# Graph attention with a layer norm on one core: the mask of the transposed scores, seeded by ScalarE in 16 of 32 tiles of a batch instead of 24

## The chip, the cores and the metric

The kernel runs on one core of a Trainium2 chip. The metric is the device time of one execution in microseconds (us); lower is better. Several executions are timed and their median is given. One execution is also recorded by the hardware profiler, and the rows below come from that one.

## The reference

```python
B, N, D, NH = 16, 512, 256, 8          # 16 graphs, 512 nodes, 256 features, 8 heads of 32
q, k, v = heads(x @ Wq), heads(x @ Wk), heads(x @ Wv)
scores = einsum('bhnd,bhmd->bhnm', q, k) / sqrt(32)
scores = where(adj.astype(bool)[:, None], scores, -inf)
attn = softmax(scores, axis=-1)
out = relu(merge(einsum('bhnm,bhmd->bhnd', attn, v))) @ Wo
return layernorm(x + out)               # over the last axis, eps 1e-5
```

Everything is float32, and `adj` is an int32 matrix of 512 by 512 for each of the 16 graphs.

## The kernel before

A graph (a batch here) has 32 score tiles of 128 by 512: two groups of four heads, and in each group four blocks of 128 rows times four heads. A tile has the number n from 0 to 31: `place(n)` splits it into the head group, the row block t and the head in the group. Each tile is computed twice by TensorE (PE). `scores` (L411) makes the tile S, into which VectorE (DVE) adds the mask and takes the row maximum (`maximum`, L665). `scores_transposed` (L428) makes the transposed tile S^T, now with the row maximum subtracted by one more row of the packed operand; it needs the transposed mask added as well, and ScalarE (ACT) takes its exponential (`probs`, L570) and writes it as `probs_t`. The products with V (`probs_times_v`, L444) and the row sums (L457) read `probs_t`; GpSimd (POOL) adds the tiles of a head for the row sums (L774).

The mask gets into S^T in two ways. For a tile whose number modulo 8 is in `SEEDED`, ACT copies the transposed mask (bfloat16) into the PSUM bank ahead of the product (`seed`, L580), and PE's product adds to what it finds there. For the other tiles PE makes the product with `start=True` and then adds the mask by a second product with an identity (L432). Before, `SEEDED` is (0, 1, 2, 3, 4, 5): 24 tiles of 32 are seeded. The S^T tiles go round three PSUM banks (`ST_BANKS`), so tile n uses the bank that tile n - 3 has left. A seed of tile n is given to ACT two tiles ahead (`AHEAD`): right behind the exponential of tile n - 2.

All engines run a program written out by hand, position by position. A batch's period has 32 positions. At position p, PE issues S^T tile p + 8 (the last eight positions already take tiles 0 to 7 of the next batch), then S tile p of the next batch, then what the table `EXTRA` lists there: products with V ("pv"), row sums ("den"), transposes ("x_t", "max_t", "mask_t"), projections ("qk", "v") and the output projection ("out"). ACT at the same position does the exponential of tile p + 8, the seed of tile p + 10 if there is one, and its own list `SCALAR_EXTRA`; DVE does the maximum of S tile p and `VECTOR_EXTRA`; POOL has `GPSIMD_EXTRA`. Every engine works its own list strictly in order and waits on semaphores. S goes round two banks, so S tile p waits until DVE has finished the maximum of tile p - 2 (`max_done`). A tile that is not seeded waits only for the exponential of tile n - 3 (`probs_ready`), a seeded one for its seed (`mask_seeded`). The row block "out" at position 4 needs a PSUM bank that DVE's `copy_x_lo` (L673) reads last, and that copy comes behind ACT's `copy_x_hi` (L586). DVE makes the masks (L688) between its maxima.

Batches 2 to 11 run in a hardware loop of two batches per turn; the others are written out. In the last batch PE has no S tiles and no projections of a next batch to compute.

Of the kernel before, what the change touches and what calls it, by code (L numbers as in the profile page):

```python
# [28 lines left out]
SLOTS = 4  # L29


SEEDED = (0, 1, 2, 3, 4, 5)
AHEAD = 2
ST_BANKS = 3
WARM_UP = 20
# [122 lines left out]
def graph_attention(nc, x, adj, wq, wk, wv, wo, out):  # L158
    with ExitStack() as ctx:
# [112 lines left out]
        def seeds_before(n):  # L272

            return sum(i % (2 * NT) in SEEDED for i in range(n))

# [543 lines left out]
```

## Time and profile before

| | us |
|---|---|
| median of three runs (795.16 to 801.64) | 796.65 |
| the profiled execution, its own time | 795.24 |
| its span from first to last instruction | 793.4 |
| PE busy | 729.0 (92%) |
| ACT busy | 629.4 (79%) |
| DVE busy | 573.9 (72%) |
| POOL busy | 537.4 (68%) |

The profile gives each instruction's start and duration. For PE the end of a product is modelled and the next one overlaps it, so what a product costs in a row of products is read from start to start. "PEld" is the loading of a product's weights, which runs beside the product ahead of it. Idle time of an engine matters only if PE, or whatever sets the end, has to wait for it.

### The profile page before, as it was taken

What the parts mean: (1) busy time and instruction counts of PE and PEld (TensorE: products, weight loads), DVE (VectorE), ACT (ScalarE), POOL (GpSimd) and SP (SyncE); (2) the same over time, 40 slices, a digit from 0 to 9 for tenths busy, and PEclk for the clock granted to TensorE, in tenths of its full rate; (3) what the DMA queues carried; (4) which work ended last, traced back from release to release, by engine and by line L of the source; (5) the groups of instructions that cost most, each with busy time, mean ns of one, the idle gap of its engine ahead of it and who ended that gap; (6) DMA issues with size and microseconds to landing.
All of it is one profiled execution on the core that took longest, in us unless ns stands there. A gap on an engine that the chain in (4) does not pass through costs nothing.

```text
span 793.4 us, 15044 instructions
## 1 busy us (share of the span) xinstructions
PE 729.0 (92%) x3963; PEld 436.0 (55%) x4024; DVE 573.9 (72%) x1477; ACT 629.4 (79%) x1220; POOL 537.4 (68%) x430
## 2 busy tenths in 40 slices
PE   6779999999998999899998999989999999999873
PEld 5444656565665556475555556656565655555422
DVE  3677687787876788677876878767787878787512
ACT  3248888979896998879797798968989897988871
POOL 4007768686976868588685868858685887869741
PEclk8779999999999999989999999999999999999996
DMA  6745544462636446244743635354362636350101
GB/s 204 167 117 123 121 123 119 131 150 93 158 84 173 93 142 150 81 119 93 193 99 119 151 98 144 98 148 120 120 159 93 149 93 173 81 134 0 54 28 53
DMA packets 63289, 94.15 MB, mean 119 GB/s; under 512 B 4768, under 2 KB 30368, under 8 KB 63232
## 3 DMA queue, kind: packets, MB, share of 16 engines
q1 hardware_dynamic: 62144, 92.49, 44.9%
q10 hardware_dynamic: 1088, 1.05, 0.4%
q8 instruction: 17, 0.28, 0.2%
q14 instruction: 40, 0.33, 0.1%
HBM read 34.60 MB, written 8.39 MB: 54 GB/s over the span
## 4 chain that ended last, share of the span: by engine, by line
PE 71%; issue 11%; DVE 9%; ACT 6%; DMA 1%; SPq 0%; DVEq 0%; ACTq 0%; POOL 0%; POOLq 0%
PE ps_st L428 14%; PE ps_s L411 14%; PE ps_pv L444 13%; PE ps_short L519 7%; PE ps_short L478 7%; PE ps_short L491 5%; PE ps_short L457 4%; DVE ps_s L665 3%; PE ps_short L467 2%; ACT probs_t L570 2%; PE ps_st L432 2%; ACT ps_st L580 1%; DVE row_max L665 1%; DVE mask L688 1%; PE ps_short L499 1%
## 5 line engine op out<-in xcount | busy, mean ns | idle before, releaser
L665 DVE CUSTOM_DVE_ANT_0 ps_s<-ps_s,mask 128x512 f32<-128x512 f32 x512 | 350.8, 700 | 144.4 <-PE ps_s L411 124.5
L570 ACT ACTIVATE probs_t<-ps_st 128x512 f32<-128x512 f32 x512 | 304.5, 606 | 95.0 <-PE ps_st L428 89.7
L774 POOL TENSOR_TENSOR probs_sum<-probs_sum,probs_t 128x512 f32<-128x512 f32 x248 | 319.1, 1317 | 5.8 <-ACT probs_t L570 1.2
L411 PE MATMUL ps_s<-k_pack,q_pack 96*128 96x512 f32 x512 | 231.3, 453 | 13.1 <-DVE row_max L665 12.5
L428 PE MATMUL ps_st<-q_pack,k_pack 97*128 97x512 f32 x512 | 231.0, 453 | 11.7 <-ACT ps_st L580 8.9
L580 ACT CAST ps_st<-mask_t 128x512 f32<-128x512 bf16 x384 | 231.1, 602 | 2.0
L774 POOL TENSOR_TENSOR probs_sum<-probs_t 128x512 f32<-128x512 f32 x124 | 154.6, 1277 | 55.8 <-ACT probs_t L570 55.8
L428 PEld LDWEIGHTS ps_st<-q_pack,k_pack 97*128 97x128 f32 x512 | 98.0, 192 | 106.6 <-issue 59.3
L785 POOL TENSOR_TENSOR attn_t<-attn_t,inv_t 128x512 f32<-128x512 f32 x32 | 40.8, 1276 | 150.7 <-DVE inv_t L706 143.3
L444 PE MATMUL ps_pv<-probs_t,v_sb 128*32 128x512 f32 x1024 | 130.6, 604 | 0.3 <-ACT probs_t L570 0.2
L411 PEld LDWEIGHTS ps_s<-k_pack,q_pack 96*128 96x128 f32 x512 | 101.0, 197 | 33.4 <-DVE row_max L665 22.2
L519 PE MATMUL ps_short<-w_o,attn_t 128*128 128x256 f32 x256 | 68.2, 403 | 8.1 <-DVE x_lo L673 4.5
L665 DVE DVE_READ_ACCUMULATOR2_ANT row_max<- 128x1 f32 x512 | 71.6, 140 | 0.0
L519 PEld LDWEIGHTS ps_short<-w_o,attn_t 128*128 128x128 f32 x256 | 50.5, 202 | 21.9 <-DVE x_lo L673 9.5
L688 DVE TENSOR_SCALAR mask<-adj_in 128x512 bf16<-128x512 int32 x64 | 56.9, 891 | 0.0
L620 ACT ACTIVATE y<-y,shift,rstd 128x256 f32<-128x256 f32 x64 | 38.5, 608 | 16.4 <-DVE shift L730 16.4
L444 PEld LDWEIGHTS ps_pv<-probs_t,v_sb 128*32 128x32 f32 x1024 | 23.5, 108 | 48.7 <-issue 34.9
L780 POOL TENSOR_TENSOR rstd<-var_eps,minus_half 128x4 f32<-128x4 f32 x16 | 16.3, 1018 | 37.0 <-DVE var_eps L726 36.8
L491 PE MATMUL ps_short<-w_hi_v,x_hi 128*128 128x256 f32 x128 | 36.2, 283 | 1.0 <-DVE x_lo L673 1.0
L491 PE MATMUL ps_short<-w_lo_v,x_hi 128*128 128x256 f32 x128 | 36.1, 282 | 0.0
L491 PE MATMUL ps_short<-w_hi_v,x_lo 128*128 128x256 f32 x128 | 36.0, 282 | 0.0
L609 ACT COPY mask_t<-ps_short 128x512 bf16<-128x512 bf16 x64 | 35.0, 616 | 0.0
(100 smaller groups left out, 808.9 us busy)
## 6 DMA issues: line engine op xcount, KB each, us to landing
adj_in<-in_adj SPq DMA_DIRECT2D x32, 512.0 KB, 4.1
q_pack<-hi_q SPq DMA_DIRECT2D x64, 256.0 KB, 4.1
k_pack<-hi_k SPq DMA_DIRECT2D x64, 256.0 KB, 4.8
q_pack<-lo_q SPq DMA_DIRECT2D x32, 256.0 KB, 3.7
k_pack<-lo_k SPq DMA_DIRECT2D x32, 256.0 KB, 5.8
y<-in_x SPq DMA_DIRECT2D x16, 512.0 KB, 3.5
out<-y SPq DMA_DIRECT2D x16, 512.0 KB, 3.0
x_in<-in_x SPq DMA_DIRECT2D x30, 256.0 KB, 2.7
```

The source lines that it names most:

```text
L411: pe.matmul(ps_s[n % 2][:, :], q_pack[b.parity][0:ROWS, g * HG + i, t * P:(t + 1) * P], k_pack[b.parity][0:ROWS, g * HG + i, :], start=Tru ...
L428: mm = pe.matmul(bank[:, :], k_pack[b.parity][0:ROWS + 1, g * HG + i, t * P:(t + 1) * P], q_pack[b.parity][0:ROWS + 1, g * HG + i, :], sta ...
L444: mm = pe.matmul(ps_pv[i * DK:(i + 1) * DK, :], v_sb[b.parity][:, t, h * DK:(h + 1) * DK], probs_t[:, slot_of(g, t), i, :], start=(t == 0) ...
L478: mm = pe.matmul(bank[:, :], w[n][:, k, cols], xt[b.parity][:, k, :], start=(k == 0 and i == 0), stop=(k == KT - 1 and i == 2))
L491: mm = pe.matmul(bank[:, i * D:(i + 1) * D], xt[b.parity][:, k, at], w["v"][:, k, :], start=(k == 0 and p == 0), stop=(k == KT - 1 and p = ...
L519: mm = pe.matmul(bank[:, i * D:(i + 1) * D], attn_t[g][:, t * P:(t + 1) * P], w_o[:, g, :], start=(g == 0), stop=(g == G - 1))
L570: act.activation(probs_t[:, slot_of(g, t), i, :], ps_st[n % ST_BANKS][:, :], ACT.Exp, scale=SCALE).then_inc(probs_ready, 1)
L580: act.copy(ps_st[n % ST_BANKS][:, :], mask_t[b.parity][:, place(n)[1], :]).then_inc(mask_seeded, 1)
L665: dve.tensor_tensor_reduce(ps_s[n % 2][:, :], ps_s[n % 2][:, :], mask[b.parity][:, t, :], 1.0, -3.0e38, ALU.add, ALU.max, row_max[b.parity ...
L688: dve.tensor_scalar(mask[b.parity][:, t, :], adj_in[:, t % 2, :], 0, MASKED, ALU.is_equal, ALU.mult).then_inc(mask_made, 1)
L774: ins = pool.tensor_tensor(probs_sum[g][:, i, :], so_far[:, i, :], probs_t[:, slot_of(g, t), i, :], ALU.add)
L785: pool.tensor_tensor(attn_t[g][:, :], attn_t[g][:, :], inv_t[:, :], ALU.mult).then_inc(attn_ready, 1)
```

## The change

```diff
-SEEDED = (0, 1, 2, 3, 4, 5)
+SEEDED = (0, 2, 4, 6)
```

Of eight tiles in a row, tiles 1, 3 and 5 lose their seed on ACT and get a mask product on PE, and tile 6 gets a seed and loses its mask product. Per batch 24 seeds become 16 and 8 mask products become 16.

On PE, in the part ahead of the loop, S^T tiles 1 and 2 of batch 1 and what stands behind them (`ps_st` is S^T, `ps_s` is S of the next batch, the number is the bank). Before:

```order
L444 MATMUL ps_pv<-probs_t,v_sb0 32x512 x8
L428 MATMUL ps_st1<-q_pack1,k_pack1 128x512
L411 MATMUL ps_s1<-k_pack1,q_pack1 128x512
L428 MATMUL ps_st2<-q_pack1,k_pack1 128x512
L411 MATMUL ps_s0<-k_pack1,q_pack1 128x512
```

and after:

```order
L444 MATMUL ps_pv<-probs_t,v_sb0 32x512 x8
L428 MATMUL ps_st1<-q_pack1,k_pack1 128x512
L432 MATMUL ps_st1<-mask_t1,ident_bf 128x512
L411 MATMUL ps_s1<-k_pack1,q_pack1 128x512
L428 MATMUL ps_st2<-q_pack1,k_pack1 128x512
L411 MATMUL ps_s0<-k_pack1,q_pack1 128x512
```

The mask product stands between tile 1 of S^T and the S tile of position 25, so that S tile and all behind it come later on PE.

On PE a little further, tiles 5, 6 and 7 (positions 29 to 31). Before:

```order
L428 MATMUL ps_st2<-q_pack1,k_pack1 128x512
L411 MATMUL ps_s1<-k_pack1,q_pack1 128x512
L428 MATMUL ps_st0<-q_pack1,k_pack1 128x512
L432 MATMUL ps_st0<-mask_t1,ident_bf 128x512
L411 MATMUL ps_s0<-k_pack1,q_pack1 128x512
```

and after:

```order
L428 MATMUL ps_st2<-q_pack1,k_pack1 128x512
L432 MATMUL ps_st2<-mask_t1,ident_bf 128x512
L411 MATMUL ps_s1<-k_pack1,q_pack1 128x512
L428 MATMUL ps_st0<-q_pack1,k_pack1 128x512
L411 MATMUL ps_s0<-k_pack1,q_pack1 128x512
```

The mask product of tile 6 has moved up to tile 5, ahead of the S tile of position 29; the S tile of position 30 follows tile 6 directly.

On ACT, the exponentials of tiles 1 to 6 of the same batch and the seeds between them. Before:

```order
L570 ACTIVATE probs_t<-ps_st1 128x512
L580 CAST ps_st0<-mask_t1 128x512
L570 ACTIVATE probs_t<-ps_st2 128x512
L580 CAST ps_st1<-mask_t1 128x512
L570 ACTIVATE probs_t<-ps_st0 128x512
L580 CAST ps_st2<-mask_t1 128x512
L570 ACTIVATE probs_t<-ps_st1 128x512
L593 CAST hi_q1<-ps_short0 128x512
L570 ACTIVATE probs_t<-ps_st2 128x512
L570 ACTIVATE probs_t<-ps_st0 128x512
```

and after:

```order
L570 ACTIVATE probs_t<-ps_st1 128x512
L570 ACTIVATE probs_t<-ps_st2 128x512
L580 CAST ps_st1<-mask_t1 128x512
L570 ACTIVATE probs_t<-ps_st0 128x512
L570 ACTIVATE probs_t<-ps_st1 128x512
L580 CAST ps_st0<-mask_t1 128x512
L593 CAST hi_q1<-ps_short0 128x512
L570 ACTIVATE probs_t<-ps_st2 128x512
L570 ACTIVATE probs_t<-ps_st0 128x512
```

Seeds of tiles 3 and 5 are gone, and a seed of tile 6 stands behind the exponential of tile 4, ahead of the copy of q.

## Rows read from the trace of the kernel before

**Rows 1.** The page, part 1: busy us, share of the span, instructions.

```profile
PE 729.0 (92%) x3963; PEld 436.0 (55%) x4024; DVE 573.9 (72%) x1477; ACT 629.4 (79%) x1220; POOL 537.4 (68%) x430
```

**Rows 2.** The page, part 4: the chain that ended last, shares of span.

```profile
PE 71%; issue 11%; DVE 9%; ACT 6%; DMA 1%; SPq 0%; DVEq 0%; ACTq 0%; POOL 0%; POOLq 0%
```

**Rows 3.** Windows, a middle batch and the last: PE, PEld, DVE, ACT, POOL busy, PEclk.

```profile
181.98:226.57 44.59, 43.40 (x246) 26.14 (x249) 35.70 (x93) 39.04 (x77) 34.15 (x28) 1.00 0.50 131
...
731.26:768.50 37.24, 30.61 (x147) 12.68 (x148) 13.60 (x36) 31.54 (x62) 26.21 (x22) 0.95 0.09 30
```

**Rows 4.** Waits of PE from 181.98 to 226.57 us: total, times, longest.

```profile
PE ps_s L411 <- DVE row_max L665: 0.6, 1, 0.6
PE ps_short L519 <- DVE x_lo L673: 0.5, 1, 0.5
```

**Rows 5.** Waits of PE from 731.26 to 771 us, the last batch.

```profile
PE ps_st L428 <- ACT ps_st L580: 6.2, 10, 1.3
```

**Rows 6.** Groups by line, whole span: count, busy us, mean ns, idle before.

```profile
L580 ACT CAST ps_st<-mask_t 128x512 f32<-128x512 bf16 x384 | 231.1, 602 | 2.0
...
L411 PEld LDWEIGHTS ps_s<-k_pack,q_pack 96*128 96x128 f32 x512 | 101.0, 197 | 33.4 <-DVE row_max L665 22.2 <-issue 2.1
...
L432 PEld LDWEIGHTS ps_st<-mask_t,ident_bf 128*128 128x128 bf16 x128 | 12.4, 97 | 33.5 <-issue 33.5
```

**Rows 7.** Waits for ACT's seeds, whole span: total, times, longest.

```profile
PEld ps_st L428 <- ACT ps_st L580: 31.5, 64, 1.8
...
PE ps_st L428 <- ACT ps_st L580: 8.9, 16, 1.3
```

**Rows 8.** Waits of PE from 90 to 720 us, fourteen batches.

```profile
PE ps_st L428 <- ACT ps_st L580: 1.1, 3, 0.5
```

**Rows 9.** Timeline of PE, tiles 1 to 8: start, duration, instruction, idle before.

```profile
184.50 0.50 PE L428 MATMUL ps_st<-q_pack,k_pack 97*128 97x512 f32 x1
184.84 0.40 PE L411 MATMUL ps_s<-k_pack,q_pack 96*128 96x512 f32 x1
185.08 0.40 PE L428 MATMUL ps_st<-q_pack,k_pack 97*128 97x512 f32 x1
...
188.84 0.40 PE L411 MATMUL ps_s<-k_pack,q_pack 96*128 96x512 f32 x1
189.08 0.39 PE L428 MATMUL ps_st<-q_pack,k_pack 97*128 97x512 f32 x1
190.03 0.50 PE L411 MATMUL ps_s<-k_pack,q_pack 96*128 96x512 f32 x1 [0.56 <-DVE row_max L665]
...
191.06 0.39 PE L428 MATMUL ps_st<-q_pack,k_pack 97*128 97x512 f32 x1
191.29 0.39 PE L432 MATMUL ps_st<-mask_t,ident_bf 128*128 128x512 bf16 x1
191.33 0.59 PE L411 MATMUL ps_s<-k_pack,q_pack 96*128 96x512 f32 x1
191.76 0.40 PE L428 MATMUL ps_st<-q_pack,k_pack 97*128 97x512 f32 x1
```

**Rows 10.** Timeline of DVE, S tiles of positions 25 to 28.

```profile
185.43 0.70 DVE L665 CUSTOM_DVE_ANT_0 ps_s<-ps_s,mask 128x512 f32<-128x512 f32 x1 [1.76 <-PE ps_s L411]
...
187.79 1.52 DVE L688 TENSOR_SCALAR mask<-adj_in 128x512 bf16<-128x512 int32 x1
189.22 0.69 DVE L665 CUSTOM_DVE_ANT_0 ps_s<-ps_s,mask 128x512 f32<-128x512 f32 x1
```

**Rows 11.** Line 688 alone: ns minimum, median, maximum.

```profile
L688 DVE TENSOR_SCALAR mask<-adj_in x64: 407/841/1516, 8.1 to 694.7; 128x512 bf16<-128x512 int32 x64
```

**Rows 12.** Timeline of ACT, DVE and PE up to the output projection of position 4.

```profile
198.51 0.59 ACT L586 CAST x_hi<-ps_short 128x512 fp32r<-128x512 f32 x1
...
199.13 0.69 DVE L673 TENSOR_TENSOR x_lo<-ps_short,x_hi 128x512 fp32r<-128x512 f32 x1 [0.48 <-ACT x_hi L586]
...
199.87 1.13 PE L519 MATMUL ps_short<-w_o,attn_t 128*128 128x256 f32 x4 [0.51 <-DVE x_lo L673]
```

## The prediction

> **What bounds the kernel now.** I read the page's busy shares first: PE has 729.0 us of a span of 793.4, ACT 629.4 [rows 1]. The share alone decides nothing, so the chain that ended last comes next: 71% of it is PE's own work, ACT has 6% and DVE 9% [rows 2]. Then one batch by itself. The starts of S^T tile 0 of two neighbouring batches lie at 181.98 and 226.57 us, so this batch takes 44.59 us, and PE is busy for 43.40 of them at the full granted clock, ACT for 39.04 [rows 3]. What is left to PE is 1.2 us of idle time. The waits of PE in that batch name nearly all of it: 0.6 us in one wait for DVE's row maximum and 0.5 us in one wait for DVE's `x_lo`; no wait for an ACT seed is long enough to be listed [rows 4]. So in a middle batch PE sets the pace and ACT follows. The last batch is another regime: PE is busy for 30.61 of 37.24 us and ACT for 31.54 [rows 3], and there PE waits 6.2 us in ten waits for ACT's seeds [rows 5].
>
> **What the change removes.** ACT loses 8 seeds in each of 16 batches, 128 of 384, at 602 ns each [rows 6]: 77 us of ACT's busy time, some 4.8 us per batch. Where ACT is not on the path this pays nothing; it makes ACT's idle time longer. What it can pay at most is what PE waits for seeds. Over the whole span that is 8.9 us in 16 waits of PE's own [rows 7]; of these the fourteen batches between 90 and 720 us hold only 1.1 us [rows 8], and most of the rest is the last batch's 6.2.
>
> **What it adds.** PE gets 128 more mask products, 8 per batch. Their price is read from start to start. S^T, mask and S of tile 7 take from 191.06 to 191.76 us, 0.70 us for three products; a neighbouring pair without a mask, 188.84 to 189.08, gives 0.24 for one [rows 9]. (The start of the S product at 191.33, 0.04 behind the mask, is the model's; the three together are sound.) I take 0.235 us: 128 x 0.235 = 30.1 us if all lie on the path.
>
> **Behind a product with V.** Tiles 1, 9 and 25 of a batch stand behind float32 products with V or row sums. There S^T to S takes 184.50 to 184.84, 0.34 instead of 0.24 [rows 9]: the weights of S come late. The mask's own weights load in 97 ns against 197 ns for those of S [rows 6], so a mask product put between can be streaming while S's weights load. I take the 0.10 us as hidden then: 3 x 16 x 0.10 = 4.8 us less. The other end is nothing saved.
>
> **What lies beside other work.** Two waits of a middle batch can swallow a mask product.
>
> At position 30 the S product waits 0.56 us for the maximum of S tile 28 [rows 9]. DVE is behind there: it starts on S tile 25 at 185.43, after waiting for PE, then works without a pause through three maxima and two masks until tile 28 at 189.22 [rows 10]. The masks of tiles 3 and 5 make PE 0.47 us later by then, and the one taken from tile 6 gives 0.235 back, so PE arrives 0.235 us later relative to DVE's chain. The mask of tile 1 comes ahead of S tile 25 and shifts DVE with it, so it is not swallowed. That is 0.24 us a batch, with the wait's 0.56 as the upper end.
>
> DVE's mask at 187.79 takes 1.52 us [rows 10]; the 64 of them run from 0.41 to 1.52 [rows 11]. By the Trainium skill's SBUF page, "Who interferes with whom", such a single-source VectorE operation and a GpSimd operation exclude each other on a shared port for a whole instruction; the spread of durations agrees with that. By that rule the mask's end would be tied to GpSimd's instruction and not to PE, and the wait would swallow the mask of tile 1 as well (0.235 - 0.10 us): 15 x 0.14 = 2.1 us less than the sum below.
>
> At position 4 the output projection waits 0.51 us for `x_lo`, which follows ACT's `x_hi` [rows 12]. That copy stands behind the exponential of tile 10 and the seed of tile 12, both of which stay, so the chain starts at S^T tile 10 as before. The mask product of tile 11 lies between and disappears in the wait: 0.235 us a batch. The masks of tiles 13 and 14 change places and cancel. In positions 8 to 15 no wait of this size stands, so tiles 17, 19, 21 and 22 count in full.
>
> In fifteen batches this is 15 x (0.24 + 0.235) = 7.1 us. In the last batch the 8 mask products (1.9 us, of which 0.3 is already taken off above) lie within PE's 6.2 us of waits [rows 5]: 1.6 us. What ACT's shorter list saves there I bound by 0 and by the 6.2 and take as 0: an exponential, the seed behind it and the product after that still follow one another from tile to tile. The idle time of a middle batch that the two waits do not explain, 1.19 - 0.56 - 0.51 = 0.12 us, I let vanish too: 15 x 0.12 = 1.8 us, between 0 and that.
>
> A new wait could come where a seed is added, at tiles 6, 14, 22 and 30. ACT reaches it behind one exponential with one seed less in its list ahead of it, and PE needs two tiles more to get there, so I cost it at nothing; if ACT were late by one seed, 0.6 us [rows 6], four times a batch, it would be 38 us, and the wait for the seed would be listed.
>
> **The sum.** 30.1 - 4.8 - 7.1 - 1.6 - 1.8 = 14.8 us, on the profiled execution's own 795.24: 810. The median of the runs shown is 1.4 us above the profiled execution; I leave that inside the range.
>
> **The rivals.** *Nothing is swallowed* and no weights are hidden: 30.1 us less the last batch's 1.9 gives 823. For it: DVE's and ACT's chains are themselves paced by PE and may shift along. Against it: the 0.51 and 0.56 us are real idle time of PE.
>
> *PE's idle time takes it all.* If a middle batch uses up its 1.19 us of idle time (44.59 - 43.40), each grows by 8 x 0.235 - 0.3 - 1.19 = 0.4 us, 15 x 0.4 = 6: 801, no change that could be told. For it: ACT's relief reaches DVE through `hi` and `x_hi`. Against it: mask products stand at fixed places, and the waits are at two.
>
> *ACT's seeds set the pace*, and the kernel gets faster. Waits of PE and of the weight loads for seeds add up to 8.9 + 31.5 = 40.4 us [rows 7]. If all of that were path and went with the lost seeds, the time would be 795.24 - 40.4 + 30.1 = 785. It decides where PE is really idle under those waits, that is, if their places show gaps between PE's starts. Against it: a weight load that waits while the product ahead still runs costs nothing, and PE's own waits in fourteen batches are 1.1 us [rows 8]. The Trainium skill speaks for this rival: its Perfetto Trace Analysis page, "Identifying the Most-Contended Engine", would have TensorE's headroom judged by the weight loads' busy share and not by the products'; here that is 55%, and ACT with 79% would be the engine to relieve. The middle batch's row, PE busy for 43.40 of 44.59 us with starts 0.24 apart, speaks against using it so here.
>
> **How the numbers follow.** Some 1% either way is what a measurement of this kernel can tell from no change: 788.7 to 804.6. The forecast (804 to 818) gets 0.56, nothing swallowed 0.14, idle time takes it all 0.22, ACT's pace 0.08. Slower by over 1% is the first two, less a little of the forecast's lower edge: 0.67. Faster: 0.07, as that rival reaches 1% only when nearly all its waits are path. Within 1%: 0.26. The range goes from 798, below the idle-time case, to 822, near the case in which nothing is swallowed.
>
> **What would show it.** Right: 256 seeds on ACT and 256 mask products; three products of an unseeded tile still in 0.70 us; S^T to S behind a product with V no longer 0.34; a middle batch of 45.6 us (44.59 + 1.88 - 0.3 - 0.48 - 0.12); the wait at position 30 down from 0.56 to about 0.3 and that at position 4 from 0.51 to about 0.3; ACT's idle time up by more than 77 us. Wrong: a middle batch under 44.9 or over 46.3, PE waits for seeds at tiles 6, 14, 22 or 30, or a last batch that is much shorter.

## The result, and the profile after

The changed kernel takes 829.81 us (median of four runs, 827.28 to 831.19), the kernel before in the same comparison 798.05 (795.16 to 801.64). The ratio is 1.039 with a 95% interval of 1.034 to 1.045: slower, and above the 822 at which the forecast range ended. The profiled execution of after took 829.04 us with a span of 827.3, so 33.8 us more than before (33.9 in the span). The page, parts 1 and 4:

```profile
PE 762.2 (92%) x4089; PEld 442.5 (53%) x4152; DVE 584.0 (71%) x1477; ACT 570.0 (69%) x1092; POOL 536.0 (65%) x430
...
PE 74%; issue 10%; DVE 9%; ACT 3%; DMA 1%; DVEq 0%; SPq 0%; POOL 0%; ACTq 0%; POOLq 0%
```

ACT is busy for 59 us less, PE for 33 us more [rows 1], and ACT's share of the chain halves [rows 2]. (The 77 us that the prediction took off ACT count each seed at its full 0.60 us; in ACT's rows a seed and the exponential behind it start some 0.5 us apart and overlap.) Its groups (count, busy us, mean ns, idle before):

```profile
L570 ACT ACTIVATE probs_t<-ps_st 128x512 f32<-128x512 f32 x512 | 299.7, 602 | 170.8 <-PE ps_st L428 104.8
...
L580 ACT CAST ps_st<-mask_t 128x512 f32<-128x512 bf16 x256 | 153.8, 601 | 1.5
...
L432 PEld LDWEIGHTS ps_st<-mask_t,ident_bf 128*128 128x128 bf16 x256 | 25.1, 98 | 61.9 <-issue 59.7
```

There are 256 seeds and 256 mask products, as the change asks for, and ACT sits idle for PE's S^T tiles. A middle batch and the last one (PE, PEld, DVE, ACT, POOL busy, PEclk), and PE's waits in that middle batch, then in the last one:

```profile
283.76:330.66 46.90, 45.40 (x254) 26.48 (x257) 36.80 (x93) 35.36 (x69) 33.91 (x28) 1.00 0.49 123
763.64:803.84 40.20, 33.57 (x159) 13.69 (x164) 13.20 (x36) 28.08 (x55) 26.27 (x22) 0.92 0.08 27
```

```profile
PE ps_s L411 <- DVE row_max L665: 0.8, 2, 0.5
PE ps_short L519 <- DVE x_lo L673: 0.5, 1, 0.5
```

```profile
PE ps_st L428 <- ACT ps_st L580: 6.4, 8, 1.3
```

The middle batch is 2.31 us longer, not the 1.0 forecast [rows 3]. 1.88 us would be the bare price of eight mask products. PE's idle time did not shrink: it was 1.19 us and is 1.50, and the wait for DVE grew from one of 0.6 to two that add up to 0.8 [rows 4]. The last batch, up to 0.6 us behind the start of its last S^T tile in both kernels, grew from 37.24 to 40.20 us, with a mean granted clock of 0.92 instead of 0.95.

**Where the 33.8 us lie.** From the starts of S^T tiles, read off PE's timeline: a batch in the loop without a turn takes 46.90 instead of 44.57 us (medians of batches 3, 5, 7, 9 and 11; batches count from 0). Ten batches (3 to 12) make 10 x 2.33 = 23.3 us. Batches 1, 2, 13 and 14 grew by 1.23, 1.36, 1.16 and 1.11, together 4.9; the first and the last batch with start and tail by 1.4 (from S^T tile 0 to tile 31 the last batch grew by 3.0, and what follows it shrank by 1.5). The remaining 4.2 stand at the four places where the hardware loop turns. The loop batch, cut into S^T tiles 0 to 7, 8 to 15, 16 to 23 and 24 to 31, in us; the forecast's 1.0 is split by its own terms (0.47 for two net products in each part, less 0.10 in the first, second and last, less 0.24 in the first and second):

| | 0-7 | 8-15 | 16-23 | 24-31 | sum |
|---|---|---|---|---|---|
| before | 9.76 | 11.74 | 11.89 | 11.17 | 44.57 |
| after | 10.87 | 12.19 | 12.29 | 11.56 | 46.90 |
| forecast growth | 0.13 | 0.14 | 0.47 | 0.37 | 1.0 (0.12 of idle time off) |
| measured growth | 1.11 | 0.45 | 0.40 | 0.39 | 2.33 |

The third and fourth parts came out close to the forecast, the fourth with some luck: tile 25 grew by 0.23 us where 0.135 was booked, and tile 31, for which no term stood, gave 0.04 back. The first two, where waits and credits were to give something back, did not.

**Tiles 4 to 6.** PE's timeline of after (start, duration, instruction, idle before):

```profile
289.55 0.40 PE L428 MATMUL ps_st<-q_pack,k_pack 97*128 97x512 f32 x1
290.24 0.50 PE L411 MATMUL ps_s<-k_pack,q_pack 96*128 96x512 f32 x1 [0.29 <-DVE row_max L665]
...
291.98 0.40 PE L428 MATMUL ps_st<-q_pack,k_pack 97*128 97x512 f32 x1
292.90 0.50 PE L411 MATMUL ps_s<-k_pack,q_pack 96*128 96x512 f32 x1 [0.53 <-DVE row_max L665]
```

Before there was one wait, of 0.56, behind tile 6 [rows 9]. Now that wait is still 0.53, and a second one stands behind tile 4, which takes 1.71 us from start to start instead of 1.17. DVE's timeline shows why:

```profile
287.34 0.70 DVE L665 CUSTOM_DVE_ANT_0 ps_s<-ps_s,mask 128x512 f32<-128x512 f32 x1 [2.00 <-PE ps_s L411]
...
287.96 1.56 DVE L688 TENSOR_SCALAR mask<-adj_in 128x512 bf16<-128x512 int32 x1
289.44 0.69 DVE L665 CUSTOM_DVE_ANT_0 ps_s<-ps_s,mask 128x512 f32<-128x512 f32 x1
...
290.70 1.48 DVE L688 TENSOR_SCALAR mask<-adj_in 128x512 bf16<-128x512 int32 x1
292.11 0.68 DVE L665 CUSTOM_DVE_ANT_0 ps_s<-ps_s,mask 128x512 f32<-128x512 f32 x1
```

Both masks take 1.5 us. Before, only the second did [rows 10]; the first, at the same place of the list, took 0.57. Over the whole span, with minimum, median and maximum in ns, line 688 reads (compare [rows 11]):

```profile
L688 DVE TENSOR_SCALAR mask<-adj_in x64: 407/967/1561, 8.1 to 726.3; 128x512 bf16<-128x512 int32 x64
```

In batches 1, 2, 13 and 14 the masks went the other way, from 0.55 to 0.85 and 1.50 us before to 0.42 and 1.23, or 0.67 and 1.14 us, and there tiles 0 to 7 take 9.74 to 10.01 us against 9.72 to 10.02 before. So the growth of the first part of a loop batch goes with the lengthened mask, as far as a comparison of traces can tell.

**Tiles 13 to 15**, PE's timeline of after:

```profile
303.76 0.58 PE L428 MATMUL ps_st<-q_pack,k_pack 97*128 97x512 f32 x1
304.18 0.39 PE L432 MATMUL ps_st<-mask_t,ident_bf 128*128 128x512 bf16 x1
304.22 0.59 PE L411 MATMUL ps_s<-k_pack,q_pack 96*128 96x512 f32 x1
304.65 0.40 PE L428 MATMUL ps_st<-q_pack,k_pack 97*128 97x512 f32 x1
304.88 0.40 PE L411 MATMUL ps_s<-k_pack,q_pack 96*128 96x512 f32 x1
305.12 0.39 PE L428 MATMUL ps_st<-q_pack,k_pack 97*128 97x512 f32 x1
305.35 0.39 PE L432 MATMUL ps_st<-mask_t,ident_bf 128*128 128x512 bf16 x1
305.81 0.50 PE L411 MATMUL ps_s<-k_pack,q_pack 96*128 96x512 f32 x1
```

Tile 14 has lost its mask product and takes 0.47 instead of 0.71 us. But the S product of tile 15 starts at 305.81, 0.46 behind its mask product's start, where a product takes 0.235. It uses the bank of the S product two back (304.42 if that is counted 0.235 ahead of the next S^T at 304.65), so 1.4 us pass from one to the next. Before, the same two products stood 294.26 and 295.66, also 1.40 apart, with one product more between them. The product taken out there left a gap.

**The x_lo wait and the mask in front of it.** In after:

```profile
302.98 1.13 PE L519 MATMUL ps_short<-w_o,attn_t 128*128 128x256 f32 x4 [0.49 <-DVE x_lo L673]
```

The wait is as long as before [rows 12], and yet tile 11's mask product cost nothing: tiles 11 and 12 together take 3.12 us in both. It disappeared a step earlier. Before, the weight load of S^T tile 12 waited 0.17 us for its seed; the mask product filled that time:

```profile
198.63 0.19 PEld L428 LDWEIGHTS ps_st<-q_pack,k_pack 97*128 97x128 f32 x1 [0.17 <-ACT ps_st L580]
```

**The loop's turns.** At the first of them PE's row, DVE's row and the window with the granted clock behind it:

```profile
251.21 1.11 PE L467 MATMUL ps_short<-ident,x_in 128*128 128x128 f32 x4 [3.94 <-DVE den_t L694]
```

```profile
249.10 0.70 DVE L665 CUSTOM_DVE_ANT_0 ps_s<-ps_s,mask 128x512 f32<-128x512 f32 x1 [4.99 <-issue]
```

```profile
251.20:254.00 2.80, 2.79 (x8) 1.94 (x9) 1.51 (x4) 1.21 (x3) 1.66 (x2) 0.50 0.14 20
```

DVE stands for 4.99 us with no engine named that it waits for, PE runs out of work behind it, and the granted clock is 0.50 (the 1.2 GHz level) in the 2.8 us after PE's pause. At the four turns of after this stall of DVE lasts 4.5 to 5.0 us, in the kernel before 2.6 to 3.9; behind all four turns of both kernels the granted clock is 0.50. The four turns exceed an ordinary batch by 20.6 us in after and by 16.4 before.

The DMA records hold a candidate for the stall. In each of these stalls, in all the runs of this document, one packet of 8 KB starts on the instruction queue (q14), and the stall ends 2.2 to 2.7 us behind its start. In after the packet starts 2.2 to 2.7 us into the stall, in before 0.4 to 1.3. That fits a DVE that waits for its instructions; the records don't say for which engine a packet is, so this is not shown.

### The profile page after: what moved, and what is told of

Read it like the earlier page. It is cut to its first block, busy times and chain, and to the rows that moved or that the text cites. A ratio compares the mean times of both kernels' runs of the same rounds, so it can differ in the third digit from the quotient of the medians.

```text
span 827.3 us, 15166 instructions
## 1 busy us (share of the span) xinstructions
PE 762.2 (92%) x4089; PEld 442.5 (53%) x4152; DVE 584.0 (71%) x1477; ACT 570.0 (69%) x1092; POOL 536.0 (65%) x430
## 4 chain that ended last, share of the span: by engine, by line
PE 74%; issue 10%; DVE 9%; ACT 3%; DMA 1%; DVEq 0%; SPq 0%; POOL 0%; ACTq 0%; POOLq 0%
PE ps_s L411 14%; PE ps_st L428 14%; PE ps_pv L444 13%; PE ps_short L478 7%; PE ps_short L519 7%; PE ps_short L491 6%; DVE ps_s L665 4%; PE ps_st L432 4%; PE ps_short L457 4%; PE ps_short L467 2%; DVE mask L688 2%; PE ps_short L509 1%; DVE row_max L665 1%; PE ps_short L499 1%; DVE x_lo L673 1%
## 5 line engine op out<-in xcount | busy, mean ns | idle before, releaser
L570 ACT ACTIVATE probs_t<-ps_st 128x512 f32<-128x512 f32 x512 | 299.7, 602 | 170.8 <-PE ps_st L428 104.8
L774 POOL TENSOR_TENSOR probs_sum<-probs_sum,probs_t 128x512 f32<-128x512 f32 x248 | 317.8, 1312 | 6.3 <-ACT probs_t L570 1.6
L411 PE MATMUL ps_s<-k_pack,q_pack 96*128 96x512 f32 x512 | 259.3, 508 | 14.9 <-DVE row_max L665 13.4
L428 PE MATMUL ps_st<-q_pack,k_pack 97*128 97x512 f32 x512 | 227.8, 447 | 10.0 <-ACT ps_st L580 7.9
L774 POOL TENSOR_TENSOR probs_sum<-probs_t 128x512 f32<-128x512 f32 x124 | 154.5, 1277 | 55.0 <-ACT probs_t L570 55.0
L580 ACT CAST ps_st<-mask_t 128x512 f32<-128x512 bf16 x256 | 153.8, 601 | 1.5
L411 PEld LDWEIGHTS ps_s<-k_pack,q_pack 96*128 96x128 f32 x512 | 103.1, 201 | 45.1 <-DVE row_max L665 38.8
L432 PE MATMUL ps_st<-mask_t,ident_bf 128*128 128x512 bf16 x193 | 76.0, 394 | 0.0
L688 DVE TENSOR_SCALAR mask<-adj_in 128x512 bf16<-128x512 int32 x64 | 66.7, 1045 | 0.0
L432 PEld LDWEIGHTS ps_st<-mask_t,ident_bf 128*128 128x128 bf16 x256 | 25.1, 98 | 61.9 <-issue 59.7
L603 ACT ACTIVATE q_pack<-ps_short 4x512 fp32r<-4x512 f32 x32 | 18.7, 586 | 35.7 <-PE ps_short L499 35.7
```

The lines of the kernel that those rows point to most:

```text
L411: pe.matmul(ps_s[n % 2][:, :], q_pack[b.parity][0:ROWS, g * HG + i, t * P:(t + 1) * P], k_pack[b.parity][0:ROWS, g * HG + i, :], start=Tru ...
L428: mm = pe.matmul(bank[:, :], k_pack[b.parity][0:ROWS + 1, g * HG + i, t * P:(t + 1) * P], q_pack[b.parity][0:ROWS + 1, g * HG + i, :], sta ...
L432: mm = pe.matmul(bank[:, :], ident_bf[:, :], mask_t[b.parity][:, t, :], start=False, stop=True, skip_group_check=True)
L570: act.activation(probs_t[:, slot_of(g, t), i, :], ps_st[n % ST_BANKS][:, :], ACT.Exp, scale=SCALE).then_inc(probs_ready, 1)
L580: act.copy(ps_st[n % ST_BANKS][:, :], mask_t[b.parity][:, place(n)[1], :]).then_inc(mask_seeded, 1)
L688: dve.tensor_scalar(mask[b.parity][:, t, :], adj_in[:, t % 2, :], 0, MASKED, ALU.is_equal, ALU.mult).then_inc(mask_made, 1)
```

## The experiments

The theory after the result had two parts: the masks of DVE fall together with GpSimd's additions in the loop, which lengthens them and makes PE wait; apart from that, added products cost nearly their full price, and what removed products give back is partly taken again by DVE's and ACT's answers. Rivals: the new seeds come late; or PE's products matter little and ACT's seeds set the pace. Medians of four runs each, ten for e5, e11 and e12; before had 797.4 to 798.1 us beside them. "Loop batch" is the median of the five batches named above.

**1. Both masks earlier (e1 on after, e2 on before).** The two masks go from positions 25 and 27 to 24, so that they are done before PE waits for DVE:

```diff
-(25, "mask", 2, 2) ... (27, "mask", 3, 2)
+(24, "mask", 2, 2), (24, "mask", 3, 2)
```

> Kernel after, with DVE's masks of row blocks 2 and 3 made behind position 24, where DVE waits 2.0 us for PE, instead of behind positions 25 and 27. Port theory (in batches 3 to 12 these masks fall behind a GpSimd addition, take 1.5 us each and make the S products of positions 28 and 30 wait): tiles 0 to 7 of a middle batch fall from 10.87 to about 9.9 us, and the kernel from 829.8 to about 818. Pace theory (PE simply pays each mask product, the DVE chain only follows): tiles 0 to 7 stay near 10.9 and the time within 4 us of 829.8.

> Kernel before, with the same move of the two masks. Port theory: the wait of 0.56 us at position 30 goes, tiles 0 to 7 of a middle batch fall from 9.76 to about 9.3 us, and the time from 798 to about 791. Pace theory: no change, within 3 us of 798.

Measured: e1 806.94 us, ratio to before 1.011 [1.009, 1.014]; e2 787.75 us, 0.988 [0.986, 0.991]. Both gained more than the port theory expected. Tiles 0 to 7 fall from 10.87 to 9.82 us in after and from 9.76 to 9.19 in before. DVE's timeline of e1 has both masks in 1.88 us, and DVE then waits for PE again:

```profile
281.11 1.88 DVE L688 TENSOR_SCALAR mask<-adj_in 128x512 bf16<-128x512 int32 x2
283.24 0.70 DVE L665 CUSTOM_DVE_ANT_0 ps_s<-ps_s,mask 128x512 f32<-128x512 f32 x1 [0.26 <-PE ps_s L411]
```

The change still costs 19.2 us between e1 and e2. So the masks' share of the loss is real but the smaller part. Of e1's 22.9 us, ten loop batches give 9.5 and the loop's turns some 11 (they exceed a batch by 9.4 us together, not 20.6). What is left in a loop batch is e1's 45.95 against e2's 44.15: 1.80 us, where eight products at 0.235 make 1.88.

**2. GpSimd's sums narrowed (e3 on after, e4 on before).** The additions of L774 take 8 of 512 columns, and the rest of `probs_sum` holds a constant: the row sums over the heads are left out.

```diff
-pool.tensor_tensor(probs_sum[g][:, i, :], so_far[:, i, :], probs_t[...], ALU.add)
+pool.tensor_tensor(probs_sum[g][:, i, 0:8], so_far[:, i, 0:8], probs_t[..., 0:8], ALU.add)
```

> Kernel after, with GpSimd's additions for the row sums cut to 8 of 512 columns (the other columns are left at a constant), so that GpSimd holds nothing for long. Port theory: all 64 masks take about 0.42 us, no S product waits at positions 28 and 30, tiles 0 to 7 of a middle batch take about 9.7 us, and the time is about 814. Pace theory: masks may get shorter, but the time stays within 4 us of 829.8.

> Kernel before with the same cut additions. Port theory: masks of 0.42 us, the wait at position 30 gone, about 790, so that the distance between the two kernels without the port is 24 us instead of 32: fifteen batches at 1.65 us. Pace theory: distance stays at 30 us or more.

Measured: 810.25 and 788.70 us, 21.6 apart; loop batches 45.94 and 44.16 with 9.82 and 9.19 us for tiles 0 to 7, the same as e1 and e2 to 0.01 us though here the masks stayed at positions 25 and 27. Line 688 in e3:

```profile
L688 DVE TENSOR_SCALAR mask<-adj_in x64: 415/422/2101, 8.2 to 708.8; 128x512 bf16<-128x512 int32 x64
```

With GpSimd's long additions gone a mask takes 422 ns in the median, and all but the first two of the program, at 8.2 and 9.4 us, take under 0.6 us; nothing on DVE or PE was changed. That shows what lengthens the masks, and that their length is what PE waits for in tiles 0 to 7. The Trainium skill's SBUF page, "Who interferes with whom", has such a VectorE operation and a GpSimd operation exclude each other for a whole instruction; this run agrees with it (967 ns to 422).

**3. Tiles 6 and 14 keep their mask product, 5 and 13 keep their seed (e5, on e1).** The same number of seeds and products:

```diff
-SEEDED = (0, 2, 4, 6)  # i % 8
+SEEDED = (0, 2, 4, 5, 8, 10, 12, 13, 16, 18, 20, 22, 24, 26, 28, 30)  # i % TILES
```

> Kernel after with masks early (e1), but with tiles 6 and 14 of a batch left to PE and tiles 5 and 13 seeded: as many mask products as in e1, two of them one tile later. Round-trip theory (an S bank comes back from DVE 1.4 us after its product starts, and tiles 7 and 15 wait for it because the mask product that stood in that time has moved ahead of it): tiles 0 to 7 of a middle batch fall from 9.82 to about 9.55 us, tiles 8 to 15 from 12.29 to about 12.06, and the time from 807 to about 799. Price theory (every mask product costs 0.235 us wherever it stands): no change, within 2 us of 807.

Measured: 798.05 us, 0.999 [0.996, 1.003], 8.9 us less than e1. Loop batch 45.46; tiles 0 to 7 take 9.50 instead of 9.82 us, 8 to 15 take 12.13 instead of 12.29. PE's timeline, tiles 14 and 15:

```profile
296.12 0.40 PE L428 MATMUL ps_st<-q_pack,k_pack 97*128 97x512 f32 x1
296.36 0.39 PE L432 MATMUL ps_st<-mask_t,ident_bf 128*128 128x512 bf16 x1
296.40 0.59 PE L411 MATMUL ps_s<-k_pack,q_pack 96*128 96x512 f32 x1
296.83 0.40 PE L428 MATMUL ps_st<-q_pack,k_pack 97*128 97x512 f32 x1
297.07 0.39 PE L432 MATMUL ps_st<-mask_t,ident_bf 128*128 128x512 bf16 x1
297.28 0.50 PE L411 MATMUL ps_s<-k_pack,q_pack 96*128 96x512 f32 x1
```

Tile 15's S starts 0.21 behind its mask product instead of 0.46, which is no wait: the mask of tile 14 lies where PE would have waited for the bank anyway. Tile 7 takes 0.70 us again where e1 had 1.00. In e1 that was a wait of a weight load for ACT:

```profile
289.49 0.19 PEld L428 LDWEIGHTS ps_st<-q_pack,k_pack 97*128 97x128 f32 x1 [0.56 <-ACT ps_st L580]
```

This is the seed of tile 8, which stands in ACT's list behind work that the new seed of tile 6 pushed back. So a late seed, the first rival, is there at one place, two tiles behind the new seed: 0.30 us per batch. For tile 7 this is another cause than the bank that the expectation named; for tile 15 the bank is right.

**4. Only the additions, and only the removals (e9, e10, on e2).** e9 gives tiles 1, 3 and 5 modulo 8 a seed that is overwritten and a mask product (24 seeds stay on ACT, 20 products on PE per batch). e10 takes tile 6's product away and leaves tiles 1, 3 and 5 without any mask.

```diff
-if not seeded:
+if not seeded or n % 8 in (1, 3, 5):   # e9, seeds of before
+if n % 8 == 7:                         # e10, seeds (0, 2, 4, 6)
```

> Kernel before with masks early (e2), its 24 seeds unchanged, and a second mask on PE for the seeded tiles 1, 3 and 5 of eight: 12 mask products more per batch, nothing taken away. Price theory (an added product costs its 0.235 us at all of these places but tile 11, also behind a product with V): a middle batch grows from 44.15 by 11 x 0.235 = 2.6 us to about 46.7, the time to about 826. If the weights of S were hidden behind the mask product (three places at 0.135): 46.4 and 821. If waits swallow them: under 815.

> Kernel after with masks early (e1), but the mask products of tiles 1, 3 and 5 of eight left out (those tiles go without a mask): against e2 PE has four products fewer per batch, those of tiles 6, 14, 22 and 30, and nothing added. Credit theory, as in the prediction (each gives 0.235 us back): 16 x 0.94 = 15 us less than e2, about 773. Free-place theory (at tiles 6 and 14 another chain, ACT's next seed or DVE's return of the S bank, takes its place): 43.5 us a middle batch or more, 778 to 787.

Measured: e9 831.06 us, loop batch 46.69: 2.54 us for twelve products, 0.21 each. By tile, ten of them cost 0.22 to 0.24 us, tile 11's nothing, and tile 3 grows by 0.47, half of it because the S product waits for its bank, which DVE frees late, as both masks together take 2.88 us here, where e1 had 1.88:

```profile
288.89 2.88 DVE L688 TENSOR_SCALAR mask<-adj_in 128x512 bf16<-128x512 int32 x2
```

Tile 0 gives 0.10 back. e10 787.05 us, loop batch 44.09: 0.06 less for four removed products, with the new seeds of tiles 6, 14, 22 and 30 in place. By tile, against e2: tile 22 gives 0.24 back for good; tile 14's 0.24 returns at tile 15 (1.47 to 1.71); tile 6's 0.18 is more than lost at tile 7 (0.70 to 1.20), and tile 30's 0.14 at tile 29 (0.47 to 0.70). Put on top of the additions, from e9 to e1, the loop batch falls by 0.74. But 0.29 of that is tile 3's, where the masks are short again. Of the four removals only those of tiles 22 and 30 pay there too: tile 14's 0.22 returns at tile 15, and tile 6's 0.22 at tile 7 (0.70 to 1.00).

**5. No mask product at all (e6 with the seeds of before, e7 with those of after, masks early).** The tiles without a seed get no mask; L432 is left out.

> Kernel before with masks early (e2), and no mask product on PE: unseeded tiles (6 and 7 of eight) go without a mask. PE price theory: 128 products at 0.235 us less, about 758 us. If other waits fill in (S round trip, ACT's seeds): 765 or more.

> Kernel after with masks early (e1), and no mask product on PE: unseeded tiles (1, 3, 5, 7 of eight) go without a mask. PE's list is then the same as in e6 and only ACT's seeds differ, 256 instead of 384. PE price theory: the same time as e6 within 3 us, about 758. ACT theory (seeds hold up PE): faster than e6 by 5 us or more.

Measured: 784.32 and 785.49 us, loop batches 43.67 and 43.89. The price theory's 758 fails in both; the other branch of e6, 765 or more, holds: the 128 products of before are worth 3.4 us against e2, not 30. PE's waits for seeds in e6 and e7 (code lines stand 3 earlier):

```profile
PE ps_st L428 <- ACT ps_st L577: 18.1, 43, 1.3
```

```profile
PE ps_st L428 <- ACT ps_st L577: 17.2, 27, 1.3
```

Without the products PE waits longer for seeds (8.9 us in e2) and for DVE. In the kernel with the seeds of before, the mask products stood for the most part in time that PE would have spent waiting. And e7 has 128 seeds fewer than e6 at the same products, and is no faster: the lost seeds and the new ones together are worth nothing here (tile 31 takes 0.31 us less, tiles 7 and 29 together 0.50 more). The rival of ACT's pace falls with that.

**6. More seeds instead (e8, masks early).** Seven of eight tiles seeded, `SEEDED = (0, 1, 2, 3, 4, 5, 6)`.

> Kernel before with masks early (e2), and 28 tiles of 32 seeded: tiles 0 to 6 of eight; 64 mask products fewer on PE, 64 seeds more on ACT. PE price theory: 787.75 - 64 x 0.235 = 773 us. If ACT sets the pace once it has 41 us of work in a batch of 44: 785 or more.

Measured: 816.45 us, 1.024 [1.018, 1.029]; loop batch 45.30. PE's waits for seeds:

```profile
PE ps_st L428 <- ACT ps_st L580: 24.6, 46, 1.3
```

They nearly tripled against e2's 8.9. In a loop batch tiles 7 and 29, ahead of PE's two waits for seeds (0.33 and 0.58 us), grow by 0.50 and 0.74, and tiles 6 and 30, whose mask products are gone, give 0.33 back; tile 3 grows by 0.46 for another reason, as the masks take 2.63 us together and DVE is late. So in this direction late seeds do hold PE up, but not alone, and ACT (40.76 us busy of 45.30) isn't full.

**7. The output projection a position later (e11, e12, on e2).** The row block of position 4, with its 0.5 us wait, goes to position 5; e12 seeds tile 22 as well.

```diff
-(4, "out", 0, 0, -1)
+(5, "out", 0, 0, -1)
```

> Kernel before with masks early (e2), and the first output projection moved from position 4 to 5, behind the 0.5 us wait for x_lo. If that wait is real idle time of PE, a middle batch falls from 44.15 to about 43.7 us and the time to about 781. If another wait takes its place: 786 or more.

> e11 with tile 22 of a batch seeded as well (25 seeds). e6 showed the mask product of tile 22 to be path: 0.23 us a batch, so about 3.5 us less than e11. If ACT, one seed longer, becomes the bound there as in e8: no gain or a loss.

Measured: 794.54 and 797.99 us, against e2's 787.75: the second branch of both expectations. Loop batches take 44.47 and 44.40 us instead of 44.15, tiles 8 to 15 take 12.22 and 12.21 instead of 11.89. The wait for `x_lo` is gone, and another has taken its place: in a loop batch of e11 PE now waits 0.8 us for ACT's seed of tile 13, ahead of the projection:

```profile
PE ps_st L428 <- ACT ps_st L580: 0.8, 1, 0.8
```

The best kernel found is e2, the kernel before with its two masks earlier: 1.2% faster than before.

## Why the prediction was wrong

The direction was right, and the size was less than half: +14.8 us forecast, +33.8 in the profiled execution (+31.8 in the medians). By its own steps:

- **What bounds the kernel: held.** PE sets the pace of a middle batch. e7 against e6 gives the seeds of ACT no value, and e9 gives added products 0.21 us each.
- **128 at 0.235 us: held as a price for additions,** with 0.70 us for the three products of an unseeded tile 7 in after. It failed as a credit. The product that tiles 6, 14, 22 and 30 lose was booked at the full price four times a batch. In after tiles 22 and 30 give 0.22 and 0.24 back, tiles 6 and 14 nothing; alone the four removals are worth 0.06 us (e10), as PE then waits for ACT or DVE beside them. "The masks of tiles 13 and 14 change places and cancel" was wrong by 0.23: tile 13's is paid, tile 14's comes back as a wait for the S bank (0.46 from its mask product's start, not 0.235). That is 0.23 in each of fifteen batches, 3.5 us.
- **Weights hidden behind V products, 4.8 us: failed.** Tiles 1, 9 and 25 take 0.23, 0.22 and 0.23 us more (e2 to e1): the full price. The other end, nothing saved, was the right one.
- **The wait at position 30 swallows 0.24 us: failed, and this step was the costliest.** DVE's chain was taken as fixed while PE moved. It was not: the first mask went from 0.57 to 1.56 us, the wait stayed at 0.53 and a second one came. Tiles 0 to 7 were to grow by 0.13 us and grew by 1.11, of which tile 4, ahead of the new wait, has 0.54; with the masks moved out of the way they grow by 0.63 (e1 to e2). That is about 0.5 us in each of ten batches, some 5 us. In e1 the turns shortened too, by 11 us, but that part is not shown to be the masks' doing (below). The prediction's further estimate, that the wait would swallow the mask product of tile 1 as well, had the wrong sign: the masks that GpSimd lengthens added a second wait, and e3 has neither. Which addition of GpSimd a mask falls behind was not varied by itself; that a small shift of PE decides it is an inference.
- **Tile 11 is swallowed: held in size, at another place.** The x_lo wait stayed at 0.49 us and did not fall to 0.3, as tile 12's seed took up the product ahead of it.
- **The last batch hides its eight products, 1.6 us: failed for the most part.** Its S^T tiles 0 to 23 take 28.42 to 28.46 us in after, e1 and e3 and 27.63 to 27.66 in before, e2 and e4: 0.8 us more, of the 1.41 that six products cost. From tile 24 to tile 31 these runs vary between 7.4 and 11.1 us, so the last two products can't be told there. PE's waits for seeds there did not shrink: 6.4 us in 8 against 6.2 in 10 [rows 5].
- **Remaining idle time vanishes, 1.8 us: failed.** It rose from 1.19 to 1.50 us in the batch shown.
- **New seeds cost nothing: nearly.** In e1 tile 6's seed makes tile 8's late, 0.30 us a batch. In after that is covered by the longer wait for DVE (tile 7 takes 0.70).
- **The loop's turns: not in the prediction at all.** They add 4.2 us in after. Why DVE's stall there is up to 5.0 us in after but 2.7 to 2.9 in e1 was not settled; no run isolates it. Moving the masks shortened the turns in e1 (20.6 to 9.4 us) and hardly in e2 (16.4 to 15.9), and e9, with the masks moved, has 21.2. The clock goes with part of it: in e1 the two turns behind which the granted clock stays at 1.00 exceed a batch by 1.9 us each, the two at 0.50 by 2.7 and 2.9; in e2 it is 2.9 and 3.0 against 4.9 and 5.0.

The rival "nothing is swallowed" (823) came nearest, and without mask trouble a loop batch grows as it says, by 1.80 of 1.88 us (e2 to e1). That is a sum that meets by luck: tile 11's product is swallowed after all and tiles 0, 3, 8, 20 and 31 take 0.04 to 0.10 us less each than their price, while the credits of tiles 6 and 14 are lost at tiles 7 and 15. The rival "ACT's seeds set the pace" got its test in e7 and fell. The Trainium skill's Perfetto Trace Analysis page, "Identifying the Most-Contended Engine", judges TensorE's headroom by MFU (the share of its peak arithmetic) and by the busy share of its weight loads. The weight loads take 55% here and ACT 79%, and the measurement decides against relieving ACT on that ground: with 128 seeds fewer at the same products the time did not fall (785.49 us in e7, 784.32 in e6).

## What to carry to other kernels

The price of an instruction on the bounding engine depends on its place: twelve products added cost 0.21 us each, 0.22 to 0.24 at ten of the places, while leaving out all eight that e2 has saved 0.06 us each, as they covered waits. So book an added instruction in full unless a wait behind it is shown to stay put, and book a removed one only after asking which answer of another engine (a bank, a seed) is due next. A wait swallows work only if the chain that ends it doesn't move, and where that chain holds an operation whose time depends on another engine's phase, move the operation away before anything is compared, and read its length again in each variant: at their new place the same two masks took 1.88 us in e1 and 2.88 in e9.

## What the runs showed of the hardware

A DVE mask of 128 by 512 takes 0.41 us by itself and up to 1.56 when GpSimd's additions of 1.3 us run beside it; the median is 967 ns in after and 422 with GpSimd's columns cut. An S bank comes back 1.40 us after its product's start, through a row maximum of 0.70 us and its 0.14 us accumulator read, so with four products between two uses of the bank (five steps of 0.235, 1.18 us) PE waits for it, and with five (1.41) it doesn't. At the turn of a hardware loop DVE stood 2.6 to 5.0 us with no releaser in the trace; each of these stalls ended 2.2 to 2.7 us after an 8 KB packet started on the instruction queue, and the granted clock was 0.50 behind all four turns of before and after and behind two of four in e1 and e2.
